# A binarised convolution block with band attention and top-2 experts on eight cores: another order of steps behind the batch norm, and the first convolution in halved units

## The chip, the cores and the metric

The kernel runs on all 8 cores of one Trainium2 chip, one program on each. The time is the device time in microseconds (us) of the slowest core. Each core's TensorE does the matrix products, VectorE and ScalarE the elementwise work, GpSimd some of it, and SyncE issues the transfers between the chip's main memory (HBM) and the on-chip memories: SBUF, and PSUM, into which TensorE writes.

## The reference, cut to what matters

```python
def reference(x, ...):                      # x: (32, 128, 28, 28) float32
    out = conv3x3(binarize(x), binarize(w1))            # +1 / -1 everywhere
    out = clip(batchnorm_train(out, gamma1, beta1), -1, 1)
    out = conv3x3(binarize(out), binarize(w2)) + x      # residual
    x = clip(batchnorm_train(out, gamma2, beta2), -1, 1)
    t = to_tokens(x)                                    # (32, 784, 128)
    y = layernorm(t)
    h = tanh(y @ Wt [query] + y @ Wx [key] + bh)        # 32 units
    a = softmax(h @ Wa + ba over a band of 32 keys)
    t = t + a @ y
    y = layernorm(t)
    logits = y @ router_w.T                             # 8 experts, top 2
    t = t + y + sum over experts of combine[e] * (gelu(y @ w1[e] + b1[e]) @ w2[e] + b2[e])
    return from_tokens(t)
```

batchnorm_train takes mean and variance over all 32 images.

## The kernel before

Every core computes both convolutions for all 32 images, since each needs the statistics of the whole batch, and the rest for its own four images only; each gets the images with its own four first. There is no exchange between cores.

**Convolutions.** The images go in 16 pairs. One image of a pair is packed into the other's numbers (HIGH = 2047), so that one pass of nine matmuls per half image serves both. `keep_weights` copies the turned, binarised weights from PSUM and scales them: 4.0 for the first convolution, and a value with the sign of gamma1 for the second (`gside`). `spreads` forms the sums from which the variance comes, with EPS in them. Statistics in the units of the integers end as one threshold per channel for the second convolution.

**Behind the second batch norm** (scale and bias are made at L1194 to L1197) a core has 4 images of 784 tokens. Attention runs in 2 batches b, each the same half (392 tokens) of all four images. The expert part runs in 8 chains of 392 tokens, n = 4 b + j for image j. The names of the steps, as they stand in the table `ORDER`, with the engine and the line by which the trace shows them:

- `batch_norm b j` (VectorE L1227 or, for the six in `BN_ACT`, ScalarE L895), `clip` (VectorE L1232), `turn_windows` (TensorE L1485: windows of tokens, transposed and centred, into PSUM), `square_windows` (ScalarE L902), `window_sum`, `window_var` (VectorE L1235, L1238), `window_rstd` (GpSimd L752, a power of -0.5 on 128x4), `normalise` (VectorE L1241).
- `keys`, `queries` (TensorE L1507, L1498), `spread_rstd` (L1519), `keep_rstd` (ScalarE L908), `scale_queries`, `scale_keys` (VectorE L1249, L1257), `put_queries` (ScalarE L911).
- `add b p`, p = 0 to 7: sums of queries and keys for 4 of the 32 offsets, on 128x1664 or 128x1792 (L545; VectorE, but GpSimd for p = 2 and 5), `tanh` on them (ScalarE L915), `score` (TensorE L1530). The sums have a ring of four buffers, so sum p + 4 waits for score p.
- softmax: `band`, `band_max`, `subtract_max` (VectorE L1270, L1276, L1279), `exp` (ScalarE L925), `sum`, `inverse`, `divide` (VectorE L1282, L1285, L1288), `widen` (GpSimd L764, 112x512, from SBUF to SBUF), `turn_probs` (TensorE L1552), `keep_probs` (ScalarE L931), `weigh_values` (TensorE L1564), `add_values` (VectorE L1292).
- the second layer norm: `turn_t1` (TensorE L1576 to L1579), `square_t1` (ScalarE L943), `t1_sum`, `t1_var` (VectorE L1299, L1304), `t1_rstd` (GpSimd L773, a power on 98x4), `t1_normalise` (VectorE L1309), `turn_x2` (TensorE L1585), `high_x2` (ScalarE L950), `low_x2`, `residual` (VectorE L1316, L1319).
- routing: `logits`, `logit_sum`, `top`, `gap`, `top_index`, `chosen`, `gate` (ScalarE L953, a tanh), `tilt`, `weights`, `round_weights`, `rest_weights` (VectorE L1322 to L1356), `turn_weights` (TensorE L1602), `keep_weights` (ScalarE L963, L968). SyncE then stores the 8 weights of each token to HBM (L610) and reads them back spread over all 128 partitions (L616).
- experts, e = 0 to 7 per chain: `up` (TensorE L1617 to L1619), `gelu` (ScalarE L985), `weigh` (VectorE L1366: hidden values times spread weights, both in SBUF), `down` (TensorE L1642, or three float16 products at L1636 to L1639 for the 18 in `SPLIT_DOWN`, behind `high_product` on ScalarE L979 and `low_product` on VectorE L1372), `finish` (VectorE L1378).
- preparation of the expert weights: `scale_w1`, `high_w1`, `scale_w2`, `high_w2` (ScalarE L886, L889, L892, L972, each 128x1024), `low_w1`, `low_w2`, `router_halves` (GpSimd L746, L749, L741 to L743).
- `keep_warm 0 j`: warm-up matmuls with a result that nobody reads (L1391), as many as `WARM_UP[2 + j]` says.

All five engines run through the same table, each doing the steps that are its own, strictly in the table's order. Semaphores make them wait for each other. So a place in the table sets the order on an engine, and a step that waits holds everything behind it on its engine. ScalarE's tanh and exp use one table of functions, gelu another; where the next function is not in the loaded one, a table load stands in its queue.

## Time and profile before

| | |
|---|---|
| time of the runs, us | 277.69, 279.38, 280.15 (median 279.38) |
| the profiled execution | 278.1 us; span of core 5, the slowest, 276.3 us |
| spans of the eight cores | 272.2 to 276.3 us |
| busy share of the span (core 5) | TensorE 91%, VectorE 86%, ScalarE 72%, GpSimd 22% |
| chain of work that ended last | TensorE 47%, SyncE's queue 21%, ScalarE 13%, VectorE 8%, between instructions 6%, transfers 3% |

The span runs from a core's first instruction to its last. Busy shares are means over stages with different limits: up to about 60 us the loads of the images set the pace, then the second convolution keeps TensorE busy up to the second batch norm, whose result is there at 125 us, and then comes the part whose steps are listed above.

### The profile page before, as it was taken

How to read it: one execution, taken by the hardware profiler on the slowest of the kernel's cores; microseconds unless marked ns; L12 is line 12 of the kernel's file. 1: busy time of each engine (PE TensorE's matmuls, PEld its weight loads, DVE VectorE, ACT ScalarE, POOL GpSimd, SP SyncE). 2: the span in 40 equal slices, each digit the busy share in tenths (PEclk: the TensorE clock that was granted, in tenths of full speed). 3: DMA queues.
4: the chain of work that ended last, by engine and by line, in shares of the span. 5: the costliest groups of instructions: out<-in, count | busy, mean ns of one | idle time of the engine just before them, and what ended most of it. 6: DMA issues, size and time to landing. Idle time of an engine off the chain costs nothing.

```text
span 276.3 us, 5056 instructions; the slowest of 8 cores (272.2 to 276.3 us)
## 1 busy us (share of the span) xinstructions
PE 250.9 (91%) x1669; PEld 149.8 (54%) x1669; DVE 236.6 (86%) x625; ACT 199.9 (72%) x355; POOL 61.6 (22%) x97
## 2 busy tenths in 40 slices
PE   7999999949999999888886596789999999999995
PEld 4466566535555565546631352556665666766552
DVE  1599997886799999878899999898979989999684
ACT  2268888860689898999599579877866776777761
POOL 7200001523000000004855667141071030110000
PEclk9999999997999999999999989999999999999999
DMA  7999995700000000000000000060625527174370
GB/s 198 285 327 321 320 324 207 215 5 0 1 0 2 0 1 2 0 1 2 0 2 0 0 2 0 4 232 5 232 58 210 161 106 241 34 255 131 137 292 30
DMA packets 11930, 30.00 MB, mean 109 GB/s; under 512 B 2200, under 2 KB 5504, under 8 KB 11904
## 3 DMA queue, kind: packets, MB, share of 16 engines
q1 hardware_dynamic: 11904, 29.69, 32.4%
q8 instruction: 13, 0.21, 0.3%
q14 instruction: 13, 0.11, 0.2%
HBM read 27.98 MB, written 1.71 MB: 107 GB/s over the span
## 4 chain that ended last, share of the span: by engine, by line
PE 47%; SPq 21%; ACT 13%; DVE 8%; issue 6%; DMA 3%; POOL 1%; DVEq 0%; ACTq 0%
SPq L578 10%; PE psX L1642 9%; ACT arena L915 6%; PE psX L1431 4%; SPq L600 4%; PE psA L1431 3%; PE psF L1431 3%; PE psW L1431 3%; SPq L589 3%; SPq L592 3%; ACT arena L862 3%; DMA arena<-token_weights 2%; PE psA L1564 2%; PE psF L1391 2%; PE psA L1617 2%
## 5 line engine op out<-in xcount | busy, mean ns | idle before, releaser
L1642 PE MATMUL psX<-arena,w2f 128*128 128x392 f32 x92 | 36.5, 494 | 0.2 <-DVE arena L1366 0.2
L1366 DVE TENSOR_TENSOR arena<-arena 128x392 f32<-128x392 f32 x64 | 35.3, 578 | 1.2 <-ACT arena L985 0.6
L915 ACT ACTIVATE arena<-arena,bh 128x1568 f32<-128x1568 f32 x16 | 24.6, 1594 | 1.6 <-DVE arena L545 1.6
L1431 PE MATMUL psF<-arena 128*128 128x392 f16 (+2 forms) x144 | 24.7, 325 | 0.5 <-DVE arena L1027 0.5
L1431 PE MATMUL psA<-arena 128*128 128x392 f16 (+2 forms) x144 | 24.7, 325 | 0.2 <-DVE arena L1064 0.2
L1431 PE MATMUL psX<-arena 128*128 128x392 f16 (+2 forms) x144 | 24.8, 325 | 0.0
L1431 PE MATMUL psW<-arena 128*128 128x392 f16 (+2 forms) x144 | 24.7, 325 | 0.0
L819 ACT ACTIVATE arena<-arena 128x1568 bf16<-128x1568 int16 (+2 forms) x17 | 22.3, 1314 | 1.2 <-DVE arena L1033 0.7
L862 ACT ACTIVATE arena<-arena 128x784 bf16<-128x784 f32 x27 | 22.9, 849 | 0.2
L985 ACT ACTIVATE arena<-psA,rwT 128x392 f32<-128x392 f32 x32 | 18.6, 582 | 5.0 <-PE psA L1619 4.9
L773 POOL TENSOR_TENSOR arena<-arena,neg_half 98x4 f32<-98x4 f32 x8 | 8.6, 1078 | 60.3 <-DVE arena L1304 60.3
L985 ACT ACTIVATE arena<-psX,rwT 128x392 f32<-128x392 f32 x32 | 18.8, 587 | 4.0 <-PE psX L1619 4.0
L1431 PEld LDWEIGHTS psF<-arena 128*128 128x128 f16 x144 | 14.0, 98 | 10.1 <-DVE arena L1027 0.8
L1431 PEld LDWEIGHTS psA<-arena 128*128 128x128 f16 x144 | 13.7, 97 | 10.3 <-DVE arena L1027 0.8
L1149 DVE SCALAR_TENSOR_TENSOR arena<-arena 128x784 f32<-128x784 f32 x16 | 15.5, 971 | 4.4 <-ACT arena L795 4.4
L1642 PEld LDWEIGHTS psX<-arena,w2f 128*128 128x128 f32 x92 | 16.4, 190 | 5.1 <-DVE arena L1366 0.6
L1431 PEld LDWEIGHTS psX<-arena 128*128 128x128 f16 x144 | 14.0, 98 | 9.4
L1431 PEld LDWEIGHTS psW<-arena 128*128 128x128 f16 x144 | 14.0, 98 | 9.4
L1530 PE MATMUL psF<-arena,wa 128*32 128x392 f32 x128 | 13.6, 504 | 5.3 <-ACT arena L915 5.3
L1027 DVE TENSOR_TENSOR arena<-arena 128x784 f16<-128x784 f16 x25 | 14.1, 565 | 0.4
L801 ACT ACTIVATE arena<-arena 128x784 f16<-128x784 f32 (+1 forms) x17 | 13.8, 811 | 0.2
L695 POOL TENSOR_TENSOR bnv<-bna,neg_half 128x1 f32<-128x1 f32 x1 | 0.6, 568 | 59.2 <-DVE bna L1102 59.2
(266 smaller groups left out, 613.9 us busy)
## 6 DMA issues: line engine op xcount, KB each, us to landing
arena<-in_x_dram SPq DMA_DIRECT2D x16, 784.0 KB, 17.6
arena<-token_weights SPq DMA_DIRECT2D x16, 784.0 KB, 6.7
out_dram<-arena SPq DMA_DIRECT2D x7, 196.0 KB, 7.8
arena<-in_L_conv_w_dram SPq DMA_DIRECT2D x2, 576.0 KB, 11.0
w1f<-in_L_ffn_w_dram SPq DMA_DIRECT2D x1, 512.0 KB, 15.0
w2f<-in_L_ffn_w_dram SPq DMA_DIRECT2D x1, 512.0 KB, 14.9
out_dram<-arena SPq DMA_DIRECT2D x2, 98.0 KB, 1.8
token_weights<-arena SPq DMA_DIRECT2D x8, 12.2 KB
```

The costliest lines, as they stand in the source:

```text
L578: sp.dma_start(xres[:, 2 * g:2 * g + 2, :], x_d[:, 2 * g:2 * g + 2, :]).then_inc(s_x[g], 16)
L801: a_.activation(halves_of(conv1[:, 2 * g + 1, :])[:, h0:h1], halves_of(rounded[:, g % 2, :])[:, h0:h1], ACT.Copy, bias=-ROUND_EVEN).then_i ...
L819: a_.activation(squares1[:, k % 2, 0:size], v, ACT.Square, accum_out=sums[:, 1, n:n + 1]).then_inc(s_sums[0], 1)
L862: a_.activation(squares, xres[:, 2 * g + high, :], ACT.Square, accum_out=sums[:, 1, at:at + 1]).then_inc(s_sums[1], 1)
L915: a_.activation(v, v, ACT.Tanh, bias=bh4[:, 0:1]).then_inc(s_tanh, 1)
L985: a_.activation(hidden[:, v % HIDDEN_RING, :], up[v % 2][:, 0:HALF], ACT.Gelu, bias=rwT[:, 1, j:j + 1], scale=1.0 / W_SCALE).then_inc(s_ge ...
L1027: v_.tensor_tensor(pads[:, n % PAD_RING, :], bits[:, g % 2, 0:T], bits[:, g % 2, T:], ALU.add).then_inc(s_padok, 1)
L1149: v_.scalar_tensor_tensor(xres[:, n, :], rounded[:, g % 2, :], ROUND_EVEN, xres[:, n, :], ALU.subtract, ALU.add, accum_out=sums[:, 0, at:a ...
L1366: v_.tensor_tensor(weighed[:, v % WEIGHED_RING, :], hidden[:, v % HIDDEN_RING, :], spread[:, b % SPREAD_RING, j * HALF:(j + 1) * HALF], AL ...
L1431: ins = mm(rows_of(dst[:, b, 0:HALF])[:, r0 - b * ROWS:r1 - b * ROWS, c0:c1], cw[:, c, k * P:(k + 1) * P], signs[:, r0 + down:r1 + down, c ...
L1530: ins = mm(psF[COLS * c:COLS * (c + 1), 0, 0:HALF], w_, h[:, (BLOCKS * b + j) % RING, at_:at_ + HALF], start=(j == 0), stop=(j == BLOCKS - 1))
L1642: mm(acc[:, 0:HALF], w2f[:, j, :], weighed[:, v % WEIGHED_RING, :], start=False, stop=(j == EXPERTS - 1)).then_inc(s_down, 1)
```

## The change

The table `ORDER` is written anew from its first step on; both tables hold the same steps, but that the new one has `keep_warm 0 2` and `keep_warm 0 3` besides. The two warm-ups of 20 and 12 matmuls become four of 20, 8, 8 and 8. The weights of the first convolution are scaled by 2.0 in place of 4.0, and EPS for its statistics is a quarter. The sets of steps that each engine does (`BN_ACT`, `POOL_ADDS`, `SPLIT_DOWN`) stay. All line numbers behind the table are 3 higher.

```diff
-WARM_UP = (15, 22, 20, 12)
+WARM_UP = (15, 22, 20, 8, 8, 8)
...
 ORDER = """
-    batch_norm 0 0, scale_w1 0 0, scale_w2 0 0, window_rstd 0 0, batch_norm 0 1, batch_norm 0 2, batch_norm 0 3,
...
+    batch_norm 0 1, router_halves 0 0, batch_norm 0 3, scale_w2 0 0, batch_norm 0 0, high_w2 0 0, clip 0 0,
...
-                scale = gside[:, 0:1] if c else 4.0
+                scale = gside[:, 0:1] if c else 2.0
...
-                mark(v_.scalar_tensor_tensor(t[:, :, 2], sums[:, 1, m0:m1], EPS * IMAGES * T / (m1 - m0), t[:, :, 2],
+                mark(v_.scalar_tensor_tensor(t[:, :, 2], sums[:, 1, m0:m1], (EPS if i else EPS / 4) * IMAGES * T / (m1 - m0), t[:, :, 2],
```

ScalarE's queue right behind the squares for the second batch norm, in the kernel before (L886, L892 and L889 prepare expert weights, L895 is the batch norm, L902 the squares of windows, L908 and L911 spread roots and queries):

```order
L886 ACTIVATE w1f<-w1f 128x1024
L892 ACTIVATE w2f<-w2f 128x1024
L895 ACTIVATE arena<-arena,bnv 128x416 x2
L895 ACTIVATE arena<-arena,bnv 128x368 x3
L902 ACTIVATE arena<-psA 128x512
L895 ACTIVATE arena<-arena,bnv 128x368
L902 ACTIVATE arena<-psA 128x512
L902 ACTIVATE arena<-psW 128x512 x2
L889 ACTIVATE w1hl<-w1f 128x1024
L902 ACTIVATE arena<-psA 128x512
L908 ACTIVATE arena<-psX 128x408
L911 ACTIVATE psF<-arena 128x472
```

The same place in the changed kernel (L898 is the batch norm, L905 the squares, L895 and L975 prepare w2, L889 and L892 w1):

```order
L898 ACTIVATE arena<-arena,bnv 128x416 x2
L895 ACTIVATE w2f<-w2f 128x1024
L975 ACTIVATE w2hl<-w2f 128x1024
L898 ACTIVATE arena<-arena,bnv 128x368 x2
L905 ACTIVATE arena<-psA 128x512 x2
L905 ACTIVATE arena<-psW 128x512 x2
L898 ACTIVATE arena<-arena,bnv 128x368 x2
L889 ACTIVATE w1f<-w1f 128x1024
L892 ACTIVATE w1hl<-w1f 128x1024
L911 ACTIVATE arena<-psX 128x408
L914 ACTIVATE psF<-arena 128x472
```

The two scalings stood ahead of the first step that needs the batch norm and stand behind it now; `high_w2` has come up from the softmax of the first batch.

ScalarE's queue at its first gelu, before (L915 tanh, L953 the gate, L985 gelu):

```order
L915 ACTIVATE arena<-arena,bh 128x4x392
L925 ACTIVATE arena<-arena 112x128
L953 ACTIVATE arena<-arena 98x8
L920 ACTIVATE arena<-psF 128x392
L925 ACTIVATE arena<-arena 112x128
L958 ACTIVATE arena<-arena 98x4x8
L943 ACTIVATE arena<-psW 98x512
L963 ACTIVATE arena<-psW 8x392
L968 ACTIVATE arena<-psW 24x392
L985 ACT_TABLE_LOAD
L985 ACTIVATE arena<-psA,rwT 128x392
```

And in the changed kernel (L918 tanh, L956 the gate, L988 gelu):

```order
L928 ACTIVATE arena<-arena 112x128 x2
L988 ACT_TABLE_LOAD
L988 ACTIVATE arena<-psA,rwT 128x392
L956 ACTIVATE arena<-arena 98x8
L918 ACTIVATE arena<-arena,bh 128x4x392
L961 ACTIVATE arena<-arena 98x4x8
L988 ACTIVATE arena<-psX,rwT 128x392
L988 ACTIVATE arena<-psA,rwT 128x392
L966 ACTIVATE arena<-psW 8x392
L971 ACTIVATE arena<-psW 24x392
L946 ACTIVATE arena<-psW 98x512
```

All eight tanh of the second batch stood ahead of the first gelu; now three do, and five stand among the gelus. Both kernels have three table loads behind the batch norm.

VectorE's queue from the sum of the third chain's squares on, before (L1299, L1304 sum and variance, L1309 the scaling that waits for GpSimd's root, L1366 `weigh`):

```order
L1299 TENSOR_REDUCE arena<-arena 98x4
L1366 TENSOR_TENSOR arena<-arena 128x392
L1304 TENSOR_SCALAR arena<-arena 98x4
L1366 TENSOR_TENSOR arena<-arena 128x392
L1309 TENSOR_TENSOR arena<-psW,arena 98x512
```

And in the changed kernel (L1302, L1307 sum and variance, L1291 `divide`, L1369 `weigh`, L1312 the scaling, L1273 `band`):

```order
L1302 TENSOR_REDUCE arena<-arena 98x4
L1307 TENSOR_SCALAR arena<-arena 98x4
L1291 TENSOR_TENSOR arena<-arena 112x128
L1369 TENSOR_TENSOR arena<-arena 128x392 x2
L1312 TENSOR_TENSOR arena<-psW,arena 98x512
L1273 TENSOR_TENSOR arena<-psF,edges 112x128 x4
```

Three operations with both inputs in SBUF now stand between the variance, which starts GpSimd's root, and the scaling that uses it; there was one.

## Rows read from the trace of the kernel before

**Rows 1.** The list of cores: span and mean granted clock, two of eight.
```profile
core 1: 273.2 us, clock 1.000
core 5: 276.3 us, clock 0.988
```

**Rows 2.** Core 5 by stretch: its length, then busy us; PEclk is TensorE's granted clock.
```profile
core 5: us, PE busy (x) PEld busy (x) DVE busy (x) ACT busy (x) POOL busy (x), PEclk, DMA share, GB/s
158.00:160.00 2.00, 2.00 (x10) 0.95 (x9) 2.00 (x2) 1.29 (x3) 2.00 (x1) 0.52 0.00 0
...
175.00:190.00 15.00, 12.58 (x95) 8.44 (x88) 13.43 (x54) 10.80 (x24) 4.21 (x4) 1.00 0.30 110
...
205.00:220.00 15.00, 14.64 (x99) 9.45 (x98) 14.37 (x56) 9.76 (x23) 2.68 (x3) 1.00 0.54 176
```

**Rows 3.** Timeline, VectorE: last batch-norm step and last outputs, core 1, then core 5.
```profile
122.27 0.22 DVE L1197 SCALAR_TENSOR_TENSOR bnv<-bna,bnv,bnp 128x1 f32<-128x1 f32 x1
...
270.19 0.63 DVE L1378 SCALAR_TENSOR_TENSOR arena<-psX,arena 128x196 f32<-128x196 f32 x2 [1.29 <-PE psX L1642]
...
125.15 0.22 DVE L1197 SCALAR_TENSOR_TENSOR bnv<-bna,bnv,bnp 128x1 f32<-128x1 f32 x1
...
273.29 0.63 DVE L1378 SCALAR_TENSOR_TENSOR arena<-psX,arena 128x196 f32<-128x196 f32 x2 [1.30 <-PE psX L1642]
```

**Rows 4.** Timeline, ScalarE, core 5: start, us, operation, [idle before <- what ended it].
```profile
123.12 1.04 ACT L886 ACTIVATE w1f<-w1f 128x1024 f32<-128x1024 f32 x1
...
125.40 3.12 ACT L895 ACTIVATE arena<-arena,bnv 128x416 f32<-128x416 f32 x5 [0.29 <-DVE bnv L1197]
128.43 0.57 ACT L902 ACTIVATE arena<-psA 128x512 f32<-128x512 f32 x1
...
139.29 1.61 ACT L915 ACTIVATE arena<-arena,bh 128x1568 f32<-128x1568 f32 x1 [0.36 <-DVE arena L545]
141.08 10.57 ACT L915 ACTIVATE arena<-arena,bh 128x1568 f32<-128x1568 f32 x7 [0.19 <-DVE arena L545]
...
178.34 1.28 ACT L985 ACT_TABLE_LOAD   x1
```

**Rows 5.** Timeline, TensorE, core 5: warm-ups (L1391), a score (L1530), values (L1564).
```profile
138.13 3.48 PE L1391 MATMUL psA<-w1hl,ident 128*128 128x392 f16 x20
...
151.70 0.86 PE L1530 MATMUL psF<-arena,wa 128*32 128x392 f32 x8 [0.63 <-ACT arena L915]
...
158.05 3.83 PE L1391 MATMUL psA<-w1hl,ident 128*128 128x392 f16 x12
161.72 1.03 PE L1564 MATMUL psA<-arena 128*128 128x104 f32 x8
```

**Rows 6.** Timeline, GpSimd, core 5: window roots (L752), a chain's root (L773), widenings (L764).
```profile
132.38 1.98 POOL L752 TENSOR_TENSOR arena<-arena,neg_half 128x4 f32<-128x4 f32 x2 [0.30 <-DVE arena L1238]
...
189.76 1.26 POOL L773 TENSOR_TENSOR arena<-arena,neg_half 98x4 f32<-98x4 f32 x1 [6.85 <-DVE arena L1304]
...
202.59 4.08 POOL L764 TENSOR_TENSOR arena<-arena,band 112x512 f32<-112x512 f32 x3
```

**Rows 7.** Timeline, VectorE, core 5.
```profile
137.36 7.28 DVE L545 TENSOR_TENSOR arena<-psF,arena 128x1664 f32<-128x1664 f32 x4 [0.22 <-ACT psF L911]
...
172.27 0.57 DVE L1316 TENSOR_TENSOR arena<-psA,arena 128x392 f16<-128x392 f32 x1 [0.30 <-ACT arena L950]
...
185.62 0.56 DVE L1366 TENSOR_TENSOR arena<-arena 128x392 f32<-128x392 f32 x1
...
202.65 0.69 DVE L1309 TENSOR_TENSOR arena<-psW,arena 98x512 f32<-98x512 f32 x1 [0.90 <-POOL arena L773]
203.26 1.03 DVE L1366 TENSOR_TENSOR arena<-arena 128x392 f32<-128x392 f32 x1
...
205.85 1.25 DVE L1366 TENSOR_TENSOR arena<-arena 128x392 f32<-128x392 f32 x1
```

**Rows 8.** Timeline, SyncE's queue, core 5: the first store of token weights.
```profile
177.97 0.28 SPq L610 DMA_DIRECT2D token_weights<-arena  x1
```

171 lines of the change are left out of this document (87 added, 84 removed).

## The prediction

> **What bounds the kernel now.** I read the list of cores first: the time is that of the slowest core, here core 5, with a span of 276.3 us; its run took 278.1, so 1.8 us lie outside the span [rows 1]. Then the busy time by stretch: TensorE is busy 12.58 of 15 us in 175 to 190, but 14.64 of 15 in 205 to 220 [rows 2]. From about 188 us on TensorE hardly ever waits, so the end is fixed by two things: when TensorE gets into that full stretch, and how much matmul work is left then. The change adds 12 warm-up matmuls, all of them before the full stretch; it takes no other work away and adds none. A gain can therefore only come from what is idle before about 200 us.
>
> The cores differ in when the second batch norm is ready, and hardly in what follows it. On core 5 its scale and bias are made at 125.15 and the last outputs are written from 273.29, 148.14 us later; on core 1 that is 122.27 to 270.19, or 147.92 [rows 3]. All that changes lies in these 148 us. On core 5 TensorE's granted clock was 0.52 in 158 to 160 [rows 2], near the lower level of 1.2 GHz; core 1 kept 2.4 GHz throughout (a mean of 1.000) [rows 1] and has the stage only 0.2 us shorter. So a dip there costs little by itself.
>
> **First convolution in halved units.** ScalarE scales the weights of the first convolution by 2.0 in place of 4.0, and an addend on VectorE is a quarter. Same instructions, same shapes: I cost it at 0.
>
> **ScalarE ahead of the attention.** Before, ScalarE scales both expert matrices while it waits for the batch norm, from 123.12 on; the first batch-norm pieces start at 125.40 and the first squares of windows at 128.43 [rows 4]. Afterwards the queue opens with two batch-norm pieces, which wait, and then two 128x1024 operations stand ahead of the other pieces. At 0.62 us a piece (3.12 for five), 1.0 for a 128x1024 operation and 0.5 for a square started behind another: 125.40 + 1.25 + 2.0 + 1.1 = 129.7 for the first square, the fourth ends at 131.7. VectorE's sums then feed GpSimd's four reciprocal roots at 1.0 us each (1.98 for two, from 132.38, so they ended at 134.36) [rows 6]: the first can start at about 131.15, the fourth ends at 135.3, **0.95 us later**. Key and query scaling and the first sum of queries and keys follow it. ScalarE must also square four more windows behind this point, and TensorE makes them only after it has spread the roots; by hand the last square ends at 140.85, where the first tanh now starts (139.29 before; the second, which waited for VectorE, at 141.08). Eight tanh at 1.51 (10.57 for seven) end at 153.0 in place of 151.65, and with them the last score: **1.35 us late** [rows 4, 5].
>
> **Warm-up ahead of the first values.** Before, 12 warm-ups stood directly ahead of the first weighing of values, at 0.3 us each on core 5 (3.83 for 12), and the values came at 161.72. Afterwards the last eight stand ahead of the turning of the probabilities, where TensorE would wait anyway; at the 0.17 us of the early warm-ups (3.48 for 20) they cost 1.4. By hand the values start at 160.2 [rows 5]. The other 16 stand between scores, which leave 0.65 us free per tanh period, and put a score off by at most 0.7 us; the score after them waits for its tanh again. They cost nothing at the end of the row.
>
> **The expert part starts earlier.** The low half of the first tokens comes at 172.27 before [rows 7]. Afterwards three of VectorE's long sums (7.28 for four, so 1.82 each) are behind it and not ahead: in the new order I get 168.3. ScalarE's first table load for the gelu comes at about 168.6 in place of 178.34 [rows 4], because five tanh (7.6 us) are now mixed among the gelus; a table load for that is not needed, since in the kernel before the gate's tanh stands between gelus without one, and the order lists three loads behind the batch norm in both. The token weights are stored from about 173.9 in place of 177.97 [rows 8]. From that store to VectorE's first product with the spread weights, at 185.62, it was 7.65 us [rows 7]; so the first product comes at about 181.7, four us earlier. Most of this is borrowed: VectorE still owes three sums (5.5), ScalarE five tanh, TensorE five scores (0.86 each, 4.3) [rows 5].
>
> **What is left of it.** I followed the queues on, each operation at its duration above, to the fourth token group, where both kernels have done the same work again. VectorE's fourth scaling starts at 202.65 before, after a wait of 0.90 for GpSimd [rows 7]; afterwards at 201.3, 1.35 earlier. TensorE's first product for the second group comes 0.9 us earlier when the uneven work is set off. So the 2.4 us that TensorE was idle in 175 to 190 [rows 2] are recovered, and the 1.35 lost in front come off. I take 1.1 between the two readings. Behind 200 us TensorE is full in both, and the gain stays as it is.
>
> **GpSimd beside VectorE.** In 202.59 to 206.67 GpSimd widens three tiles (4.08) and two of VectorE's products, of which both inputs lie in SBUF, took 1.03 and 1.25 in place of 0.56: the second ended 0.43 after GpSimd's last [rows 6, 7]. The change puts the first of these widenings beside four reads of PSUM. That frees up to 1.2 us of VectorE, at a time when TensorE is full: I count it at 0, and at 1.2 as the bound. The Trainium skill (SBUF — State Buffer, "Who interferes with whom") says that a VectorE instruction with two SBUF inputs and a GpSimd instruction that reads SBUF exclude each other for the whole instruction; these two rows agree.
>
> **Sum.** 276.3 - 1.1 = 275.2 of span, 277.0 of run beside the 278.1 profiled. The median of the three runs before was 279.38, so I predict 278.3.
>
> **Rivals.** One: the changed order runs into GpSimd's short roots. Between a variance and its scaling it puts products with two SBUF inputs (a division and two weighings in the third group), and it puts three clips among the four roots in front. No row shows one starting during a root; a root beside a product took 1.26 in place of 1.0 [rows 6], so the root at least waits. If VectorE waits as well, the clips cost 0.85 in front and the third group about 1.0 for the root plus 1.3 for the widening behind it: 3.15 in all, less the 1.1 gained, and TensorE catches up part of that in its idle time: 279.0 to 281.5, centre 280. By the same rule of the Trainium skill this is what happens, since a root also reads SBUF; the page would make the time 280.
>
> Two: the early start fills more of TensorE's idle time than my hand walk shows, and the 1.2 us of VectorE count too: 2.3 us or more gained, 274.5 to 276.6. For it speaks that TensorE waits for ScalarE at its first gelus; against it that VectorE is hardly idle before 190.
>
> Three, the slower side: ScalarE can't carry five tanh among the gelus. Scores 6 and 7 stand ahead of the second and third "down" of the first group in TensorE's order. By hand the last tanh ends at 183.5 and its score is due at 186, a slack of 2.5 us. If ScalarE falls behind by more, each us goes straight into TensorE's queue; five tanh cost 7.6, and if they are all exposed beyond the slack, 5.1 us: 283.4. It decides from 4 us of delay on.
>
> Four: the halved units or the order do nothing that can be measured: within 1 us of 279.4, which lies inside the first two cases.
>
> **Numbers.** About 1% is what a measurement of this kernel can tell from no change. Forecast (277.2 to 279.2): 0.42. No gain, or the exclusion (279.2 to 281.5): 0.32. Larger gain: 0.18. ScalarE too late: 0.08. Faster by over 1% is below 276.6: 0.2; slower by over 1%, above 282.2: 0.1; the rest 0.7. The range of 275.6 to 281.4 leaves out the far ends of the second and third rival. The likeliest case's own range is 277.2 to 279.2.
>
> **What would show it.** From the batch norm's last step to the last output: 147.0 us in place of 148.1. The fourth root about 9.9 us after that step in place of 9.2; the last of the first eight tanh ending 27.8 us after it in place of 26.5; the first gelu table load 43.5 us after it in place of 53.2; the products in the widening's stretch at 0.56. Wrong if VectorE's clips or divisions beside roots take 0.5 us or more, if TensorE waits for a score after the first expert matrices, or if TensorE is idle behind 200.

## The result and the profile after

| | before | after |
|---|---|---|
| median of the runs, us | 279.76 | 282.52 |
| ratio of the times | | **1.0121**, 95% interval 1.0071 to 1.0171 |
| profiled execution; span of its slowest core, us | 278.1; 276.3 (core 5) | 282.59; 280.7 (core 7) |
| last batch-norm step to last output, mean of eight cores (lowest to highest), us | 148.0 (147.5 to 148.9) | 149.85 (149.0 to 151.1) |
| busy share: TensorE, VectorE, ScalarE, GpSimd | 91, 86, 72, 22% | 92, 85, 71, 23% |

The change made the kernel 1.2% slower (both medians are of four runs each on one chip, so that of before is not the 279.38 of the first table; the ratio is of the fast runs alone, without slow executions such as one of 301.36 us, in which the cores of one die had a lower granted clock). The forecast was 278.3 us with 275.6 to 281.4 as its range, so the sign and the range are both missed. When the batch norm comes differs between cores and executions (121.0 to 127.6 us here, 121.8 to 128.0 in e1, whose table is that of before). So the measure below is the stage from the batch norm's last step to the start of the last two outputs, as a mean of the eight cores: it was 148.01 in the trace of before and 147.77 in e1. "Relative" means counted from that step.

The list of cores, changed kernel (before: [rows 1]):

```profile
core 1: 278.9 us, clock 0.988
...
core 7: 280.7 us, clock 0.975
```

Its timeline of VectorE, cores 1 and 7, that answers to [rows 3]:

```profile
125.28 0.22 DVE L1200 SCALAR_TENSOR_TENSOR bnv<-bna,bnv,bnp 128x1 f32<-128x1 f32 x1
...
275.90 0.63 DVE L1381 SCALAR_TENSOR_TENSOR arena<-psX,arena 128x196 f32<-128x196 f32 x2 [1.15 <-PE psX L1645]
...
127.59 0.22 DVE L1200 SCALAR_TENSOR_TENSOR bnv<-bna,bnv,bnp 128x1 f32<-128x1 f32 x1
...
277.72 0.63 DVE L1381 SCALAR_TENSOR_TENSOR arena<-psX,arena 128x196 f32<-128x196 f32 x2 [1.15 <-PE psX L1645]
```

That is 150.62 us on core 1 and 150.13 on core 7, where before had 147.92 and 148.14. The mean of the stage grew by 1.84 us, its slowest core by 2.2; the ratio's interval is 2.0 to 4.8 us of 279.8. So the stage accounts for the lower end of that interval. The slowest core had its batch norm 2.4 us later than the one of before (127.59 against 125.15), which the change does not explain: e1, with the table of before, has one at 128.04.

**Loss one, in front.** ScalarE's queue on core 7, changed kernel ([rows 4] before):

```profile
127.84 1.36 ACT L898 ACTIVATE arena<-arena,bnv 128x416 f32<-128x416 f32 x2 [2.19 <-DVE bnv L1200]
129.11 1.04 ACT L895 ACTIVATE w2f<-w2f 128x1024 f32<-128x1024 f32 x1
130.18 1.06 ACT L975 ACTIVATE w2hl<-w2f 128x1024 f16<-128x1024 f32 x1
...
132.32 1.06 ACT L905 ACTIVATE arena<-psA 128x512 f32<-128x512 f32 x2
...
145.83 12.04 ACT L918 ACTIVATE arena<-arena,bh 128x1568 f32<-128x1568 f32 x8
```

The two operations stand where the order puts them; the first square starts 4.73 relative (4.55 forecast). Then the first tanh starts at 18.24 relative, not at 15.7; core 7 is the worst, the mean of the cores is 17.34. The reason is in TensorE's timeline and the windows of the same core (columns as in [rows 2]):

```profile
138.01 1.58 PE L1522 MATMUL psX<-ident,arena 128*32 128x96 f32 x32 [3.49 <-POOL arena L755]
139.53 2.08 PE L1488 MATMUL psA<-centre,arena 128*128 128x128 f32 x8
141.39 1.91 PE L1488 MATMUL psX<-centre,arena 128*128 128x128 f32 x8
143.10 2.20 PE L1488 MATMUL psW<-centre,arena 128*128 128x128 f32 x16
```
```profile
127.60:137.60 10.00, 6.16 (x54) 4.36 (x51) 7.72 (x22) 9.63 (x14) 5.45 (x13) 0.96 0.01 2
137.60:139.60 2.00, 1.59 (x33) 1.26 (x33) 1.75 (x3) 0.00 (x0) 2.00 (x2) 0.50 0.00 0
...
175.00:190.00 15.00, 13.79 (x106) 7.85 (x106) 14.48 (x48) 14.11 (x22) 2.29 (x2) 1.00 0.27 110
205.00:220.00 15.00, 14.68 (x103) 9.72 (x101) 13.13 (x42) 10.65 (x24) 6.06 (x6) 1.00 0.33 124
```

TensorE waits 3.49 us for the roots, since `spread_rstd` now stands ahead of `turn_windows 1 0` and the roots come 1 us later. The granted clock falls to 0.50 (1.2 GHz), the spreading takes 1.58 us in place of 0.91 and the windows of the second batch 2.08, 1.91 and 2.20 in place of 1.16, 1.06 and 1.95 (at full clock, e5, same core). ScalarE's four squares of these windows stand ahead of the first tanh, and eight tanh in a row stand ahead of the whole softmax. The clock fell on all eight cores at this place. `keep_scores` starts at 30.36 relative as a mean; 27.48 before.

**Loss two, behind 200 us.** TensorE in 175 to 190 is busier than before (13.79 against 12.58), as foreseen. The stretch of 205 to 220 tells nothing yet (14.68 against 14.64 [rows 2]). The loss shows in a longer stretch, from 60 to 110 us behind `keep_scores`: core 5 before, then core 7 of the changed kernel.

```profile
212.64:262.64 50.00, 49.75 (x321) 32.22 (x320) 44.51 (x154) 35.39 (x79) 4.67 (x5) 1.00 0.43 147
```
```profile
218.85:268.85 50.00, 48.73 (x310) 30.70 (x309) 44.83 (x151) 34.83 (x78) 5.76 (x4) 1.00 0.52 166
```

TensorE's waits in 212 to 274, core 7:

```profile
PE psA L1588 <- DVE arena L1312: 0.7, 2, 0.5
PE psW L1597 <- DVE arena L1319: 0.3, 1, 0.3
PE psA L1620 <- ACT arena L988: 0.2, 1, 0.2
```

L1588 is `turn_x2`, which waits for `t1_normalise`, and L1597 is `logits`. As a mean of the cores TensorE is idle 1.27 us in that stretch; before it was 0.18.

**Loss three, on some cores.** VectorE's first product with the spread weights on core 3, and the issue of the store behind which they are read back:

```profile
183.68 1.04 DVE L1369 TENSOR_TENSOR arena<-arena 128x392 f32<-128x392 f32 x2 [2.22 <-DMA arena<-token_weights]
```
```profile
174.33 0.28 SPq L613 DMA_DIRECT2D token_weights<-arena  x1
```

It waited for the transfer 2.22 us there, 1.77 on core 1, 0.80 on core 4 and not at all on the others (before: at most 0.39). Cores 3 and 1 have the longest stages of the eight, 151.06 and 150.62.

### The profile page after: what moved, and what is told of

Its sections match the earlier page's. It is cut to its first block, busy times and chain, and to the rows that moved or that the text cites. A ratio compares the mean times of both kernels' runs of the same rounds, so it can differ in the third digit from the quotient of the medians.

```text
span 280.7 us, 5080 instructions; the slowest of 8 cores (273.3 to 280.7 us)
## 1 busy us (share of the span) xinstructions
PE 257.2 (92%) x1681; PEld 153.3 (55%) x1681; DVE 237.8 (85%) x625; ACT 198.7 (71%) x355; POOL 64.0 (23%) x97
## 4 chain that ended last, share of the span: by engine, by line
PE 36%; issue 21%; SPq 21%; DVE 7%; POOL 7%; ACT 7%; POOLq 1%; DMA 1%; DVEq 0%; ACTq 0%
SPq L581 10%; PE psX L1645 6%; PE psX L1434 4%; PE psA L1434 3%; PE psF L1434 3%; PE psW L1434 3%; SPq L603 3%; ACT arena L865 2%; SPq L595 2%; SPq L592 2%; POOL arena L776 2%; PE psF L1394 2%; POOL arena L767 2%; ACT arena L918 2%; POOL arena L755 1%
## 5 line engine op out<-in xcount | busy, mean ns | idle before, releaser
L1369 DVE TENSOR_TENSOR arena<-arena 128x392 f32<-128x392 f32 x64 | 33.6, 562 | 0.5 <-PE psX L1645 0.4
L918 ACT ACTIVATE arena<-arena,bh 128x1568 f32<-128x1568 f32 x16 | 24.5, 1595 | 1.5 <-DVE arena L548 1.5
L776 POOL TENSOR_TENSOR arena<-arena,neg_half 98x4 f32<-98x4 f32 x8 | 10.8, 1350 | 58.7 <-DVE arena L1307 58.7
L988 ACT ACTIVATE arena<-psA,rwT 128x392 f32<-128x392 f32 x32 | 18.6, 582 | 5.3 <-DVE arena L1369 2.8
L988 ACT ACTIVATE arena<-psX,rwT 128x392 f32<-128x392 f32 x32 | 18.5, 579 | 3.7 <-PE psX L1622 3.3
L548 POOL TENSOR_TENSOR arena<-arena 128x1664 f32<-128x1664 f32 x4 | 12.2, 3044 | 7.9 <-PE psF L1533 6.5
```

What stands on the lines that cost most here:

```text
L776: g_.tensor_tensor(rstd2[:, n % 2, :], lvar2[:, n % 2, :], neg_half[0:TOK, 0:LT], ALU.pow).then_inc(s_rstd2, 1)
L918: a_.activation(v, v, ACT.Tanh, bias=bh4[:, 0:1]).then_inc(s_tanh, 1)
L988: a_.activation(hidden[:, v % HIDDEN_RING, :], up[v % 2][:, 0:HALF], ACT.Gelu, bias=rwT[:, 1, j:j + 1], scale=1.0 / W_SCALE).then_inc(s_ge ...
L1369: v_.tensor_tensor(weighed[:, v % WEIGHED_RING, :], hidden[:, v % HIDDEN_RING, :], spread[:, b % SPREAD_RING, j * HALF:(j + 1) * HALF], AL ...
```

## The experiments

All ratios are against the kernel before, run on the same chip. "Stage" is the mean of the eight cores, with the lowest and highest, in one execution: that of e12 was the fastest of its twelve (274.58 us, median 276.60), that of e9 the slowest of its ten (281.44, median 279.05). So stages that differ by about 1 us are compared with care. The recorded expectations name 148.05 for e5 and 145.07 for e12, which are 0.07 and 0.04 too high.

| run | `keep_scores`, relative | stage, us | ratio, 95% interval |
|---|---|---|---|
| before / changed | 27.48 / 30.36 | 148.01 / 149.85 | 1.0121 (1.0071 to 1.0171) |
| e1 units only | 27.48 | 147.77 (147.5 to 148.3) | 0.999 (0.9964 to 1.0016) |
| e2 new front, rest of before | 30.10 | 150.73 (148.7 to 152.7) | 1.0134 (1.0092 to 1.0176) |
| e3 old front, rest of after | 27.48 | 154.21 (153.4 to 155.2) | 1.0218 (1.0179 to 1.0257) |
| e4 windows ahead of spreading | 30.12 | 150.10 (148.1 to 151.8) | 1.0112 (1.0064 to 1.0159) |
| e5 warm-ups in the wait | 28.65 | 147.98 (147.5 to 149.6) | 0.9994 (0.9949 to 1.0038) |
| e6 old tail | 30.20 | 148.99 (146.6 to 150.6) | 280.30, 281.15 and 281.17 us against a median of 279.27 |
| e7 e3, `low_w2` late | 27.48 | 154.14 (152.8 to 156.7) | 1.0222 (1.0131 to 1.0312) |
| e8 new middle alone | 27.48 | 153.10 (151.9 to 155.0) | 1.0240 (1.0158 to 1.0322) |
| e9 w2 scaled ahead of the batch norm | 26.76 | 147.00 (145.6 to 151.1) | 0.9963 (0.9933 to 0.9992) |
| e10 e9, warm-ups, old tail | 27.52 | 146.50 (145.5 to 149.2) | 0.9924 (0.9894 to 0.9954) |
| e11 e5, TensorE steps later | 28.65 | 148.99 (148.4 to 150.6) | 1.0044 (1.0016 to 1.0072) |
| **e12 e9, old tail** | 26.76 | **145.03** (144.7 to 145.9) | **0.9926** (0.9892 to 0.9960) |
| e13 e9, `low_w2` late | 26.76 | 152.59 (151.7 to 154.8) | one run: 283.71 us against a median of 278.79 |
| e14 e9, roots left alone | 26.76 | 150.69 (149.9 to 153.2) | 1.0129 (1.0077 to 1.0181) |
| e15 e12, first products later | 26.76 | 146.22 (145.9 to 146.8) | 0.9922 (0.9894 to 0.9950) |
| e16 e12, two products later | 26.76 | 147.52 (146.9 to 148.5) | 1.0030 (0.9998 to 1.0062) |

**e1: the halved units alone.**

```diff
-                scale = gside[:, 0:1] if c else 4.0
+                scale = gside[:, 0:1] if c else 2.0
```

> The kernel before with only the first convolution in halved units (scale 2.0, a quarter of EPS). All theories but one expect nothing: last batch-norm step to last output 148.0 us as a mean over the cores (before: 148.0), first convolution unchanged, a ratio of 1.000 within 0.4%. The rival is that the halved units are behind part of the 1.2%: then this kernel alone is 1 us or more slower, and the difference lies before the batch norm (121.7 to 125.2 us on the eight cores before, 121.0 to 127.6 in the changed kernel).

Nothing moved: every mark in front comes within 0.01 us of before. The units cost and bring nothing, and the whole loss is the order's.

**e2 and e3: which half of the table loses.** The new table up to `keep_scores 0 0` with the order of before behind it, and the reverse.

```diff
-    keep_scores 0 0, normalise 1 3, turn_scores 0 0, spread_rstd 1 0, band 0 0,
+    keep_scores 0 0, band 0 0, band 0 1, band_max 0 0, queries 1 0,
```

> The changed table up to and with keep_scores 0 0, behind it all other steps in the order of before. So the score of the first batch comes as late as in the changed kernel (its last copy, keep_scores, starts 30.2 us behind the batch norm in place of 27.5). Theory F (the front is the loss: late roots, TensorE waiting for them and its clock falling right behind): the 2.7 us stay, 149.5 to 150.7 us from batch norm to last output, ratio 1.006 to 1.012. Theory R (the rest is the loss, through the order in the expert part, and the front's lateness is taken up in TensorE's idle time before 190): 148.0 to 148.8, ratio 1.000 to 1.004.

> The table of before up to and with keep_scores 0 0, behind it the order of the changed kernel, with 8 warm-ups in place of 12. keep_scores starts 27.5 us behind the batch norm. Theory F: everything behind it comes 2.7 us sooner than in the changed kernel: low_x2 0 0 at 41.7, 146.8 to 147.6 us from batch norm to last output, ratio 0.992 to 0.998. Theory R: the early start is given back in the expert part: 149.0 to 150.0, ratio 1.006 to 1.012.

e2 bears out theory F, and lies just above both of its ranges (150.73 us, 1.0134): from `keep_scores` on it takes 120.64 us, and before takes 120.54, so the old rest takes up nothing of a late front. It also shows the clock apart from the order. On cores 0 and 4 the clock stayed at 1.00 in front; there the first tanh starts at 15.63 and `keep_scores` at 28.66. On the other six it fell to 0.50, and `keep_scores` starts at 30.2 to 31.3. The same program and the same wait of 3.5 us: with the fall of the clock `keep_scores` comes 1.6 to 2.6 us later.

e3 was far off both expectations, for a reason of its own: the splice put `low_w2` on GpSimd ahead of the second batch's window roots while its input, ScalarE's `high_w2`, comes late; VectorE stood 5.41 us for a root, and `band` came 5.0 us late. So its stage can't be set against either theory. Its last part can: from the fourth `t1_normalise` to the last output it takes 72.16 us behind the old front, as the changed kernel does (72.03; before 70.50). This is loss two by itself.

**e4: the windows back ahead of the spreading.**

```diff
-    window_rstd 0 3, clip 1 3, high_w1 0 0, normalise 0 1, spread_rstd 0 0, normalise 0 2, turn_windows 1 0,
+    window_rstd 0 3, clip 1 3, high_w1 0 0, normalise 0 1, turn_windows 1 0, spread_rstd 0 0, normalise 0 2,
```

> The changed kernel with one step moved: turn_windows 1 0 ahead of spread_rstd 0 0 on TensorE, as it stood before, so that TensorE has work of its own in part of its 3.5 us wait for the roots. Theory F with the clock as its larger part: the granted clock stays near 1.00 in the 8 to 16 us behind the batch norm, the first tanh starts at 15.7 to 16.2 in place of 17.2, keep_scores at 29 in place of 30.2, and 148.6 to 149.0 us from batch norm to last output (changed kernel: 149.85). If the wait itself counts and not the clock: first tanh 17, no gain. Theory R: the first tanh may come sooner, the end does not: 149.6 to 150.

A miss: the clock fell on six cores here too, and the spreading now comes 1.1 us later. On cores 1 and 6, which kept their clock, `keep_scores` starts at 29.04. The windows themselves wait 2.93 us for VectorE, and so don't fill the hole.

**e5: warm-ups in the hole.** In `spread_rstd`, ahead of its waits:

```diff
+                    if not b:
+                        warm_up(AHEAD_OF_SPREAD, rstd_bank(b), ident16[:, :], cw[:, 0, :])
```

> The changed kernel with 14 warm-up matmuls (2.4 us at full clock) ahead of the first spread_rstd on TensorE, in its wait of 3.5 us for the roots. Theory C (the front's lateness beyond ScalarE's share is the granted clock, which falls because TensorE stood still there): the clock is 1.00 on all cores in the 10 to 18 us behind the batch norm, the first tanh starts at 15.6, keep_scores at 28.65 (in e2 the two cores that kept their clock had just that; changed kernel 30.36), and 148.1 us from batch norm to last output (149.85). Rival (the clock falls by itself there, or another wait is behind it): keep_scores 30 and no gain.

Theory C to the hundredth for the front: the clock there is 1.00 on all eight cores and `keep_scores` starts at 28.65 to 28.66. The stage is 147.98. TensorE's timeline of core 7:

```profile
132.16 2.50 PE L1395 MATMUL psX<-arena,ident 128*128 128x392 f16 x14
135.71 0.91 PE L1525 MATMUL psX<-ident,arena 128*32 128x96 f32 x32 [1.05 <-POOL arena L756]
136.54 1.16 PE L1489 MATMUL psA<-centre,arena 128*128 128x128 f32 x8
```

The spreading starts at the same time relative (10.42 in both) and takes 0.91 in place of 1.58. So the clock is worth 1.7 us at `keep_scores` and 1.9 at the end. Without its fall the changed kernel is level with the kernel before, and no more: what it gains in the middle goes in loss two.

**e6: the old order behind the fourth group.**

```diff
-    gelu 2 0, turn_x2 0 3, widen 1 1, turn_probs 1 0, high_x2 0 3, low_x2 0 3, up 2 1,
+    gelu 2 0, turn_x2 0 3, weigh 1 4, weigh 1 5, low_x2 0 3, residual 0 3, gelu 2 1,
```

> The changed table up to and with turn_x2 0 3, behind it the order of before. Up to there the changed kernel had made up 2.6 of the 2.9 us that its front was late; from the fourth t1_normalise to the last output it then took 72.05 us in place of 70.5. Theory T (the order of the rest is what gives 1.5 us back: TensorE waits for VectorE in the second layer norms, 0.3 to 0.5 us in each 10 us, where it was full before): 70.5 again, 148.3 from batch norm to last output, ratio 1.001 to 1.005. Rival (a gain of the middle is borrowed and has to be paid back in any order): 149.5 or more.

Half of it: TensorE's idle time from 60 to 110 us behind `keep_scores` falls from 1.27 to 0.08 us, and from the fourth `t1_normalise` on the stage takes 71.1 us (changed kernel 72.0, before 70.5). About 0.6 us goes at the seam, where TensorE is busy 9.29 of 10 us (before 9.70): the old order has two products there (`weigh 1 4`, `weigh 1 5`), which now run beside GpSimd's three widenings. VectorE's timeline, core 6:

```profile
200.99 2.60 DVE L1370 TENSOR_TENSOR arena<-arena 128x392 f32<-128x392 f32 x2
```

In the changed kernel two such products take 1.03. On core 0, the only one that kept its clock in front, the stage is 146.56.

**e7 and e8: the new middle behind the old front.** e7 is e3 with `low_w2` where before had it; e8 has the old order behind `turn_x2 0 3` besides.

```diff
-    keep_scores 0 0, router_halves 0 0, high_w2 0 0, low_w2 0 0, window_rstd 1 1,
+    keep_scores 0 0, router_halves 0 0, high_w2 0 0, window_rstd 1 1,
...
-    t1_rstd 0 0, band 0 3,
+    t1_rstd 0 0, low_w2 0 0, band 0 3,
```

> As e3 (front of before, the rest of the changed kernel), with low_w2 put behind t1_rstd 0 0 on GpSimd, where it stood before. In e3 it stood ahead of the second batch's window roots and waited for ScalarE's high_w2; VectorE's band came 5.0 us late by it. Expected: band at 28.7 us behind the batch norm as before, and from there 118.3 us as in the changed kernel: 147.0 in all, ratio 0.994 to 0.999. If the rest of the changed kernel is worse by itself: 148.5 or more.

> Front of before (up to keep_scores 0 0), the order of the changed kernel up to turn_x2 0 3, the order of before behind it; low_w2 as in e7. If the parts add up: 27.5 + 47.4 (keep_scores to the fourth t1_normalise in the changed kernel) + 70.5 (from there, before) = 145.4 us from batch norm to last output, 2.6 us less than before, ratio 0.989 to 0.994. If the middle's gain is only borrowed: 147.5 to 148.5.

Both missed by over 7 us. `band` is back (29.1), but one of VectorE's operations, `subtract_max 0 3` (112x128, otherwise 0.28 us), took 5.58. e13 takes that up alone.

**e9: w2's preparation ahead of the batch norm.** In the changed kernel:

```diff
-    batch_norm 0 1, router_halves 0 0, batch_norm 0 3, scale_w2 0 0, batch_norm 0 0, high_w2 0 0, clip 0 0,
+    scale_w2 0 0, high_w2 0 0, batch_norm 0 1, router_halves 0 0, batch_norm 0 3, batch_norm 0 0, clip 0 0,
```

> The changed kernel with scale_w2 and high_w2 put ahead of batch_norm 0 1 in ScalarE's queue: two operations of 1.0 us that now run in its wait for the batch norm (in the kernel before two stood there too) and no longer between the pieces of the batch norm. Theory: first square of windows back at 3.3 us behind the batch norm, fourth root at 9.3 (changed kernel 10.28), so TensorE's wait for the roots shrinks from 3.5 to about 2.5 us. If it is that wait which lets the clock fall, then it stays at 1.00 on most cores, the first tanh starts at 14.7 to 15.2 and keep_scores at 27.7 to 28.2: 147.2 to 147.7 us from batch norm to last output. Rival (2.5 us of standing still is enough, or the clock falls for another reason): 0.50 in two windows of 2 us again, keep_scores 29 to 30, 148.5 to 149.5.

Better than expected. The fourth root ends at 8.38 relative, TensorE waits 1.59 us for it, the clock stays at 1.00 in front on all cores, `keep_scores` starts at 26.76 and the stage is 147.00. One edit of ScalarE's queue removes loss one with its cause. Core 7 is the exception, at 151.1, and shows loss three at its worst (VectorE's timeline, then the windows; cores 1, 3 and 5 waited 0.66, 1.23 and 1.74 us):

```profile
181.76 1.04 DVE L1369 TENSOR_TENSOR arena<-arena 128x392 f32<-128x392 f32 x2 [3.01 <-DMA arena<-token_weights]
```
```profile
177.40:181.40 4.00, 2.87 (x30) 1.72 (x20) 1.35 (x3) 3.51 (x4) 0.00 (x0) 1.00 0.60 235
181.40:187.40 6.00, 4.92 (x13) 1.88 (x14) 5.30 (x26) 1.70 (x4) 0.00 (x0) 0.52 0.05 22
```

The product waited 3.01 us for the transfer, TensorE stood still with it, its clock fell to 0.52, and the core was 5.3 us behind the others from there on.

**e10 and e12: the mends together.** e10 is e9 with e5's warm-ups and e6's seam and tail; e12 leaves the warm-ups out:

```diff
-AHEAD_OF_SPREAD = 14
...
-                    if not b:
-                        warm_up(AHEAD_OF_SPREAD, rstd_bank(b), ident16[:, :], cw[:, 0, :])
```

> e9 with the 14 warm-ups of e5 ahead of spread_rstd and the order of before behind turn_x2 0 3 (e6): the three mends together. Clock 1.00 in front on all cores, keep_scores at 27.7 to 28.0 us; from there 118.8 as in e6: 146.5 to 146.8 us from batch norm to last output, 1.2 to 1.5 less than before, ratio 0.993 to 0.997. If the mends don't add up (a mend opens the next wait): 147.5 to 148.

> e9 with the order of before behind turn_x2 0 3, and no warm-ups ahead of spread_rstd (in e10 these 14 filled more than the wait that was left and put the spreading 0.77 us off: 9.29 behind the batch norm, e9 8.52). Expected: keep_scores at 26.76 as in e9, then 118.8 as in e6 and e10 (119.0): 145.6 to 145.9 us from batch norm to last output as a mean of the cores, ratio 0.988 to 0.994. If the clock in front is on an edge and falls on some cores: keep_scores 28 on these and a mean of 146.5.

They add up. In e10 the 14 warm-ups (2.4 us) fill more than the 1.59 us of wait that is left, and put `keep_scores` off by 0.76. e12 has the shortest stage, 145.03 us, 3.0 less than before, though in its fastest execution; by the medians it is 2.2 us faster than the kernel before (276.60 against 278.79 on the same chip). The ratios of e10 and e12 don't tell the two apart (0.9924 and 0.9926), so what the warm-ups cost in e10 is shown in the front alone. The list of its cores:

```profile
core 5: 269.2 us, clock 1.000
core 6: 272.7 us, clock 1.000
```

**e11: TensorE's late steps put off.** In e5, `logits 1 0`, `turn_x2 1 1` and `turn_x2 1 3`; the last of them:

```diff
-    5 3, down 5 1, gelu 5 7, t1_normalise 1 3, down 5 2, gelu 6 0, weigh 5 4, turn_x2 1 3, weigh 5 5, weigh
-    5 6, up 6 1, high_x2 1 3, down 5 3, high_product 5 4, low_x2 1 3, high_product 5 6, up 6 2, low_product
+    5 3, down 5 1, gelu 5 7, t1_normalise 1 3, down 5 2, gelu 6 0, weigh 5 4, weigh 5 5, weigh 5 6, up 6 1,
+    turn_x2 1 3, high_x2 1 3, down 5 3, high_product 5 4, low_x2 1 3, high_product 5 6, up 6 2, low_product
```

> e5 (clock mended) with three of TensorE's steps moved back by one to three expert steps: logits 1 0 behind up 3 2, turn_x2 1 1 behind down 3 2, turn_x2 1 3 behind up 6 1. In e5 TensorE waits at these three places for VectorE (0.32, 0.17, 0.52 us). If these waits are what gives back the gain behind 200 us: TensorE's idle time from 60 us behind keep_scores on falls from 1.25 to 0.3 to 0.5 us, and 147.2 to 147.5 from batch norm to last output (e5: 148.05). Rival (VectorE is the bound there and has no time to spare, so the wait moves to the next step): idle time and end within 0.3 us of e5's.

The rival, and worse: 1.0 us slower than e5, idle time 1.57 us. TensorE's waits on core 0 in the same stretch:

```profile
PE psA L1623 <- ACT arena L989: 0.9, 1, 0.9
PE psX L1645 <- DVE arena L1376: 0.3, 1, 0.3
PE psW L1600 <- DVE arena L1320: 0.2, 1, 0.2
```

A later `turn_x2` makes `low_x2` late, VectorE waits in its turn, and the wait comes back at the next `up`.

**e13: GpSimd's `low_w2` alone.** In e9 one step moves; no input is late.

```diff
-    score 0 2, tanh 0 4, add 0 6, score 0 3, keep_warm 0 1, low_w2 0 0, tanh 0 5, add 0 7,
+    score 0 2, tanh 0 4, add 0 6, score 0 3, keep_warm 0 1, tanh 0 5, add 0 7,
...
-    tanh 1 1, t1_var 0 0, subtract_max 0 2, t1_rstd 0 0, band 0 3,
+    tanh 1 1, t1_var 0 0, subtract_max 0 2, t1_rstd 0 0, low_w2 0 0, band 0 3,
```

> e9 with one step moved on GpSimd: low_w2 0 0 (128x1024, 2.1 us, both inputs in SBUF) from behind the fifth sum to behind t1_rstd 0 0, directly ahead of add 1 5 (3.0 us, both inputs in SBUF). Theory (the two engines exclude each other, and the one that has the inputs keeps them through operations that stand back to back): VectorE's subtract_max (112x128, both inputs in SBUF, 0.28 us) that meets them takes about 5.3 us, until GpSimd's second operation ends; TensorE stands still, its clock falls, and the whole is 5 us or more later: 152 to 154 us from batch norm to last output (e9: 147.0). Rival (e7 and e8 lost their 5 us through the mixture of two tables): no operation of VectorE over 1.3 us, 147 to 148.

As the theory has it. GpSimd, VectorE and TensorE on core 0:

```profile
159.39 1.02 POOL L776 TENSOR_TENSOR arena<-arena,neg_half 98x4 f32<-98x4 f32 x1 [0.90 <-DVE arena L1307]
160.38 2.13 POOL L752 TENSOR_TENSOR w2hl<-w2f,w2hl 128x1024 f16<-128x1024 f32 x1
162.47 3.03 POOL L548 TENSOR_TENSOR arena<-arena 128x1664 f32<-128x1664 f32 x1
```
```profile
159.22 0.28 DVE L1282 TENSOR_TENSOR arena<-arena 112x128 f32<-112x128 f32 x1
...
160.06 5.58 DVE L1282 TENSOR_TENSOR arena<-arena 112x128 f32<-112x128 f32 x1
```
```profile
166.30 0.92 PE L1588 MATMUL psA<-ident,arena 98*128 98x98 f32 x4 [5.23 <-DVE arena L1312]
```

When VectorE's operation starts at 160.06, GpSimd's root (L776) is running; `low_w2` (L752) and the sum (L548) follow it without a gap. VectorE's operation ends 0.14 us behind the sum. TensorE waits 5.23 us, and its `turn_x2` then takes 0.92 in place of 0.56. The Trainium skill (SBUF — State Buffer, "Who interferes with whom") says that a VectorE instruction with two SBUF inputs contends with a GpSimd instruction that reads SBUF, and calls the shared port pair an exclusive lock. This trace agrees, and adds that the holder kept it over three instructions that stood back to back. e7 and e8 have the same three instructions and the same operation of 5.58 to 5.59 us on every core. From `keep_scores` to the fourth `t1_normalise` they take 54.43 and 54.54 us and e13 takes 53.88, where the changed kernel takes 47.46 and e12 47.12. So nearly all of their 7 us was this and not the splice.

**e14: the roots left alone.** In e9 the ten products of VectorE between a variance and its scaling go behind the scaling; one place of six:

```diff
-    t1_rstd 0 2, keep_weights 0 1, weigh 0 5, turn_scores 1 0, weigh 0 6, gelu 1 0, widen 0 3, t1_normalise 0 2,
+    t1_rstd 0 2, keep_weights 0 1, turn_scores 1 0, gelu 1 0, widen 0 3, t1_normalise 0 2, weigh 0 5, weigh 0 6,
```

> e9 with VectorE's products of two SBUF inputs taken out from between t1_var and t1_normalise of six chains (weigh, divide, low_product: 10 steps, put right behind t1_normalise). So GpSimd's root meets none of them: 1.0 us each in place of up to 2.2. Theory R1 (late roots are what makes TensorE wait for turn_x2 behind 200 us): TensorE's idle time from 60 us behind keep_scores on falls from 1.2 to 0.5 us, 146.3 to 146.6 in all. Rival (VectorE is the bound there; it now stands still through each root, 0.9 us, with its products behind): 147.5 to 149.

The rival, larger than expected. Each root now takes 1.01 us, TensorE's idle time from 60 to 110 us behind `keep_scores` rises from 1.27 to 3.05, and the stage by 3.7. VectorE now stands still through each root with its products behind it. A root that waits for VectorE's products is cheaper than VectorE that waits for the root.

**e15: work ahead of the first product.** In e12:

```diff
-    low_x2 0 1, tanh 1 6, up 0 7, residual 0 1, logits 0 1, weigh 0 0, weigh_values 0 2, weigh 0 1, tanh 1
-    7, down 0 0, logit_sum 0 1, add_values 0 2, top 0 1, down 0 1, top_index 0 1, high_t1 0 2, weigh 0 2,
-    score 1 6, gelu 0 6,
+    low_x2 0 1, tanh 1 6, up 0 7, residual 0 1, logits 0 1, weigh_values 0 2, tanh 1 7, logit_sum 0 1,
+    add_values 0 2, top 0 1, top_index 0 1, weigh 0 0, weigh 0 1, high_t1 0 2, weigh 0 2, score 1 6, down 0
+    0, down 0 1, gelu 0 6,
```

> e12 with the first two weigh of the first chain behind top_index 0 1 on VectorE and the first two down behind score 1 6 on TensorE, so that 1.9 us of other work stand ahead of the first product that needs the token weights back from HBM. In the changed kernel that product waited 0.8, 1.8 and 2.2 us for the transfer on three cores, and these have the longest stages but one; in the kernel before at most 0.4. Theory D (the round trip, exposed by the earlier expert part, sets the slow cores): no such wait over 0.5 us, all eight cores within 1 us, the slowest core 1 to 2 us better than in e12, the mean the same or 0.3 better. Rival (putting them off costs the other cores as much): mean 0.5 to 1 us worse than e12's.

Theory D holds for the wait and the spread: no wait for the transfer on any core, and the cores lie within 0.9 us. It fails for the slowest core (146.79; e12 145.87), and the mean is 1.2 us worse than e12's, a little more than the rival said. In e12 the transfer held VectorE 0.8 us at most, so there was little to win in that execution. The measured times don't tell the two apart (0.9922 and 0.9926). The eight runs of e15 lie within 1.45 us of each other and the twelve of e12 within 3.55, which would fit a transfer that holds some executions longer; no trace of the slower ones is there to show it.

**e16: the seam's two products.** In e12:

```diff
-    0 3, weigh 1 4, weigh 1 5, low_x2 0 3, residual 0 3, gelu 2 1, high_x2 0 3, weigh 1 6, logit_sum 0 3, up
+    0 3, low_x2 0 3, residual 0 3, weigh 1 4, weigh 1 5, gelu 2 1, high_x2 0 3, weigh 1 6, logit_sum 0 3, up
```

> e12 with VectorE's weigh 1 4 and weigh 1 5 behind residual 0 3 and not ahead of low_x2 0 3. In e6 and e12 the splice put these two products beside GpSimd's three widenings: 2.59 us for the two in place of 1.0, low_x2 0 3 late and TensorE waiting 0.50 us for it (logits 0 3). Theory (that is what e6 lost at its seam, and so the exclusion's third place): the two products take 1.0 to 1.3 us or meet only the last widening, the wait for logits 0 3 goes, 144.3 to 144.7 us from batch norm to last output (e12: 145.07), ratio 0.987 to 0.994. Rival (the products late hold back the down products as much): 145.0 to 145.6.

Outside both expectations: the products are fast again (1.67 us for three), and the stage is 2.5 us longer than e12's. VectorE, TensorE, the windows and ScalarE on core 0:

```profile
199.69 0.57 DVE L1320 TENSOR_TENSOR arena<-psA,arena 128x392 f16<-128x392 f32 x1 [2.20 <-ACT arena L954]
200.17 0.56 DVE L1323 TENSOR_TENSOR arena<-psA,arena 128x392 f32<-128x392 f32 x1
200.64 1.67 DVE L1370 TENSOR_TENSOR arena<-arena 128x392 f32<-128x392 f32 x3
```
```profile
202.53 1.14 PE L1568 MATMUL psA<-arena 128*128 128x96 f32 x8 [1.70 <-ACT arena L935]
```
```profile
196.00:202.00 6.00, 4.55 (x35) 2.86 (x32) 3.50 (x7) 3.53 (x9) 4.53 (x4) 1.00 0.51 143
202.00:208.00 6.00, 5.47 (x27) 3.43 (x28) 4.06 (x22) 2.65 (x7) 0.00 (x0) 0.72 0.42 161
```
```profile
201.46 0.59 ACT L989 ACTIVATE arena<-psA,rwT 128x392 f32<-128x392 f32 x1 [1.80 <-DVE arena L1370]
```

A gelu needs one of the six hidden buffers back, which these products free. So ScalarE waited 1.80 us for them with `keep_probs` behind it, TensorE 1.70 for that, and then its granted clock was 0.72 over six us in place of 1.00. Cores 2 and 5 had the same wait and kept their clock there. From the fourth `t1_normalise` on they take 72.3 us and the other six 73.8 to 74.1, where e12 takes 71.15. So the wait alone costs about 1.2 us and the clock behind it another 1.5. The 1.6 us of exclusion on VectorE cost less than that.

## Why the prediction was wrong, point by point

**First convolution in halved units: 0.** Right, by e1.

**ScalarE ahead of the attention: 1.35 us late.** At full clock right: fourth root 10.28 relative (10.15 by the sum, though its list of signs says 9.9), first tanh 15.62 in e5 (15.7) and the last of the eight ending at 27.66 (27.85), which is 1.2 us late. What failed is the sentence that a dip of the clock "costs little by itself". It was read from a dip ahead of the first values, where the kernel before had warm-ups and slack [rows 2, 5]. The prediction says that TensorE makes the windows only after it has spread the roots. It doesn't name the wait of 3.5 us that this order makes, and puts the clock behind it at nothing. There the clock falls, and windows, squares and tanh are all on the path. Price: 28.65 to 30.36, so 1.7 us; e5 shows it by taking it away.

**Warm-up ahead of the first values: 160.2.** Right for itself. Counted from the batch norm that is 35.05; at full clock 34.82 was measured (e5), with the fallen clock 36.3 to 37.4.

**The expert part starts earlier.** Right in its marks: gelu's table load and `low_x2 0 0` both at 42.8 relative in e5 (43.5 and 43.2 foreseen). The term "from that store to the first product 7.65 us" was a chain of VectorE's work before, with the transfer hidden in it. Moved forward, it was 7.04 to 9.35 us on the eight cores. This is a missed rival, the transfer that becomes exposed: 2.2 us on the worst core of the changed kernel.

**What is left of it.** The fourth scaling comes at 76.10 in e5 (76.15 foreseen), so the queue walk up to there held. "Behind 200 us TensorE is full in both, and the gain stays" failed: the walk stopped where both kernels have done the same work, but the order behind it is new as well. From that scaling to the last output it takes 72.03 us, 1.5 more than before. The traces agree on this whatever stands in front: the changed order takes 71.9 to 72.3 us there in seven (changed, e3, e4, e5, e7, e9, e13), the order of before 70.35 to 70.56 in three (before, e1, e2), and the order of before spliced on behind the changed middle 71.0 to 71.2 in five (e6, e8, e10, e12, e15). So the order makes the loss; e11 shows that more slack on TensorE doesn't mend it.

**GpSimd beside VectorE: counted 0, bound 1.2.** The two rows of 1.03 and 1.25 [rows 7] are gone, and no operation of VectorE on core 7 is stretched by more than 0.4 us. Whether the end profited from that no run shows by itself. Rival one had the rule and the wrong victim: the three clips that meet roots take 0.34 to 0.35 us, no more than the five that don't, and it is the roots that wait for products with two SBUF inputs. Core 7, GpSimd, then VectorE:

```profile
192.06 1.93 POOL L776 TENSOR_TENSOR arena<-arena,neg_half 98x4 f32<-98x4 f32 x1 [10.66 <-DVE arena L1307]
```
```profile
191.89 0.28 DVE L1291 TENSOR_TENSOR arena<-arena 112x128 f32<-112x128 f32 x1
192.09 1.03 DVE L1369 TENSOR_TENSOR arena<-arena 128x392 f32<-128x392 f32 x2
194.02 0.69 DVE L1312 TENSOR_TENSOR arena<-psW,arena 98x512 f32<-98x512 f32 x1 [0.90 <-POOL arena L776]
```

The root reads 1.93 us, 0.92 longer than alone, and ends 0.9 us behind VectorE's last product. e14 shows that giving six roots free way at once costs more.

**The sum.** 76.15 + 70.5 = 146.65 would have been the stage by the walk; 147.0 was said. 149.85 was measured: 1.67 later at the fourth scaling, which is the clock (it comes at 76.10 without its fall), and 1.53 behind it. Two terms of the forecast failed by about as much each: the clock put at nothing, and the rest behind 200 us put at nothing. Rival three (five tanh among the gelus too much for ScalarE) didn't occur: the fourth scaling would show it.

**What stays open.** Which of the moved steps behind the fourth group makes VectorE late was not found; only that the old order there mostly avoids it. One candidate stands in the trace. GpSimd's last root, beside three products of VectorE, takes 2.21 us (before, and in e12, 1.01):

```profile
253.08 2.21 POOL L776 TENSOR_TENSOR arena<-arena,neg_half 98x4 f32<-98x4 f32 x1 [12.10 <-DVE arena L1307]
```
```profile
256.07 0.56 PE L1588 MATMUL psA<-ident,arena 98*128 98x98 f32 x4 [0.51 <-DVE arena L1312]
```

VectorE's scaling waits 0.90 us for that root, and TensorE 0.51 for `turn_x2 1 3`, its longest wait there. e11 and e14 changed this place only together with others, and no run changed it alone. Why two cores of e2, two of e4, one of e6 and two of e16 kept their clock through the wait is not known.

## What to carry to other kernels

A wait of TensorE on the path has two prices, its own and that of the clock behind it: look at what runs next and whether it is on the path, and either take away the cause of the wait (e9) or fill it with warm-ups no longer than the wait (e5; in e10 they were longer and cost 0.76 us). Long GpSimd operations that read SBUF, back to back, need a place where VectorE reads PSUM; the changed order had that right, and moving one of them cost 5.6 us (e13 against e9). When a part is brought forward, look at every transfer that it hid, and walk the queues to the last row of the table, not to the point where the work done is equal: splicing two orders at such points tells in two runs which part pays, if the seam itself is looked at (e3, e6).

## What the runs showed of the hardware that was not expected

- GpSimd's hold on the inputs lasted over three operations back to back: 0.28 us of VectorE's work took 5.58 (e13, and the same in e7 and e8). The other way round, VectorE's three products kept a root of 1.0 us for 1.93.
- With a wait of 3.5 us at the same place of the same order, the clock fell on 21 of 24 cores (changed kernel 8, e2 6, e6 7) and cost 1.5 to 2.7 us until `keep_scores`. With a wait of 1.59 us there (e9, e12) or 1.05 us behind warm-ups (e5) it fell on none; but in e16 it fell, on six of eight cores, behind a wait of 1.70 in another place. So the length of one wait doesn't tell it, nor does the program alone: the same wait in the same run let it fall on some cores and not on others.
- The store of the token weights and their way back took, in one execution, 7.0 us on four cores and 10.1 us on one, counted to the first product (53.3 to 56.4 us relative in e9, the store at 46.26 on all).
